# A fused transformer block: a four-step weight decode with ScalarE spreading the bytes, and the first half's low parts on VectorE

### Which function is being tuned?

```python
def dequant_nvfp4(W_packed, scales, block=32):
    low = W_packed & 15
    high = W_packed >> 4 & 15
    idx = jnp.stack([low, high], axis=-1).reshape(N, -1)
    vals = NVFP4_LUT[idx]      # 0, .5, 1, 1.5, 2, 3, 4, 6 and their negatives
    return (vals.reshape(N, K // block, block) * scales[:, :, None]).reshape(N, K)

h = layernorm(x) * (1 + ca) + sa
x = x + ga * attention(h)                       # 1024 x 256, causal
h = layernorm(x) * (1 + cb) + sb
gate, up = h @ Wg.T, h @ Wu.T                   # Wg, Wu: 2048 x 256
x = x + gb * ((gelu(gate) * up) @ Wd.T)         # Wd: 256 x 2048
```

### What was edited?

- ScalarE takes the low byte of each packed word, multiplies it by 2^9 + 2^21 and writes an int32 (`spread`), which puts the two codes where their magnitude bits belong in two fp16 halves. VectorE then needs four steps instead of seven: signs (mask and shift), magnitudes (mask and or), and the two multiplications by the scales. The packed words and the scales have a semaphore each.
- In the first half, VectorE makes the low parts of the weights from group 2 on and of all products; GpSimd makes the low parts of groups 0 and 1, then one rsqrt, and then waits for the second half.
- The decode steps are placed anew: five of them, not eight, before unit 0 beside those of groups 0 and 1, one for each of the units 0 to 2, then two for each unit.
- The two spread tiles take 3 KB more in each partition; `wo_hi` shares the space of `ga_t`.

```diff
@@ -41,6 +42,8 @@
 SCALE = float(1.0 / np.sqrt(np.float32(DC)))
 RSQRT_SEED = float(0x5F3759DF)
 FP16_BIAS = 2.0 ** 14
+SPREAD = float((1 << 9) + (1 << 21))
+MAGNITUDE, SIGN = 0x0E000E00, 0x10001000
 
 
 
...
@@ -58,10 +61,9 @@
 M_SA, M_CA, M_SB, M_CB, M_N = 0, 2, 4, 6, 8
 RING = 3
 N_LN1, N_LNC, N_LN2 = 0, 2, 4
-DECODE_STEPS = 7
+DECODE_STEPS = 4
 EARLY = 2
-POOL_UNITS = 2 * (GROUPS - 1)
-STEPS_AT_START = 8
+STEPS_AT_START = 5
 H0_BLOCK = 4
 H1_UNIT = 12
 
...
@@ -104,7 +106,7 @@
         gb_b = sb("gb_b", [P, D])
         wsum = sb("wsum", [DLAT, D])
         wo = sb("wo", [P, D])
-        wo_hi = sb("wo_hi", [P, D], F32R)
+        wo_hi = ga_t[:, 0, :].bitcast(F32R)
         WOS = sb("WOS", [P, OW], F32R)
         wc_mean = sb("wc_mean", [P, KT])
         wcc = sb("wcc", [P, KT, DC])
...
@@ -137,7 +139,7 @@
         OS = sb("OS", [P, HALF], F32R)
         H = sb("H", [P, 2, 2, 2, HALF], F32R)
 
-        dec_a = sb("dec_a", [P, WORDS], I32)
+        dec_a = sb("dec_a", [P, 2, WORDS], I32)
         dec_b = sb("dec_b", [P, WORDS], I32)
         WS = sb("WS", [P, 2, 2, 2, 3, 2 * P], F32R)
 
...
@@ -281,6 +288,16 @@
 
             return (Y, Y + 1) if isinstance(n, int) and n == 1 else (GATE, UP)
 
+        def low_gu(engine, G, par, g):
+            engine.wait_ge(wgu_hi, G + 1)
+            engine.tensor_tensor(WS[:, par, 1, :, 0:2, :], wgroup(g)[:, :, 0:2, :],
+                                 WS[:, par, 0, :, 0:2, :].bitcast(F32), ALU.subtract).then_inc(wgu_lo, 1)
+
+        def low_d(engine, G, par, g):
+            engine.wait_ge(wd_hi, G + 1)
+            engine.tensor_tensor(WS[:, par, 1, :, 2, :], wgroup(g)[:, :, 2, :],
+                                 WS[:, par, 0, :, 2, :].bitcast(F32), ALU.subtract).then_inc(wd_lo, 1)
+
         block = ctx.enter_context(nc.Block())
 
 
...
@@ -293,11 +310,11 @@
             sp.dma_start(wmod_sb[:, :, 2 * D:], wmod_d[:, :, 2 * D:]).then_inc(wmod_in[1], 16)
             sp.dma_start(rope_sb[:], rope).then_inc(rope_in, 16)
             for g in range(GROUPS):
-                sp.dma_start(wbuf[:, g, 0, :].bitcast(I32), packed[g]).then_inc(grp_in[g], 16)
+                sp.dma_start(wbuf[:, g, 0, :].bitcast(I32), packed[g]).then_inc(bits_in[g], 16)
 
                 sp.dma_start(wbuf[:, g, 1, :],
                              scales[g].unsqueeze(1).to_broadcast([P // REP, REP, WORDS])
-                             ).then_inc(grp_in[g], 16)
+                             ).then_inc(scale_in[g], 16)
             for i in range(0, TILES, 2):
                 sp.wait_ge(y_ready, i + 2)
                 sp.dma_start(out_d[:, i:i + 2, :], xres[:, i:i + 2, :]).then_inc(out_done, 16)
...
@@ -375,6 +392,14 @@
                 act.wait_ge(h_full, 2 + e + 1)
                 act.activation(H[:, 1, 0, e, :], hfull[:, e, :], ACT.Copy).then_inc(h_hi, 1)
 
+            def spread(g):
+
+                act.wait_ge(bits_in[g], 16)
+                if g >= 2:
+                    act.wait_ge(spread_used, g - 1)
+                low_bytes = wbuf[:, g, 0, :].bitcast(U8)[:, ::4]
+                act.activation(dec_a[:, g % 2, :], low_bytes, ACT.Copy, scale=SPREAD).then_inc(spread_done, 1)
+
             def split_gu(G, g, static=True):
                 if static and G < GROUPS:
                     act.wait_ge(dec_done, G + 1)
...
@@ -404,11 +429,14 @@
                 act.activation(IS[:, b, 0, :], inter[:, b, :], ACT.Copy).then_inc(i_hi, 1)
 
             norm1_out(0)
+            spread(0)
             v_high(0)
             qk_high(0)
+            spread(1)
             norm1_out(1)
             max_rows(0)
             exps(0, 0, HT)
+            spread(2)
             out_high(0)
             v_high(1)
             split_gu(0, 0)
...
@@ -416,6 +444,7 @@
             qk_high(1)
             act.wait_ge(gb_done, 1)
             act.activation(gb_b[:], bank(3, D), ACT.Copy).then_inc(gb_out, 1)
+            spread(3)
             max_rows(1)
             exps(1, 0, H0_BLOCK)
             stage_h0()
...
@@ -436,6 +465,8 @@
                     split_d(G, G % GROUPS)
                 if n in (H1_UNIT, H1_UNIT + 1):
                     stage_h1(n - H1_UNIT)
+                if n % 2 == 0 and 4 <= n // 2 + 3 < GROUPS:
+                    spread(n // 2 + 3)
             with act.Fori(0, 3) as it:
                 for j in range(4):
                     k = 2 + j // 2
...
@@ -490,36 +521,20 @@
             add_bias(0)
             rsqrt(N_LNC + 1)
             add_bias(1)
-            def low_gu(G, par, g):
-                pool.wait_ge(wgu_hi, G + 1)
-                pool.tensor_tensor(WS[:, par, 1, :, 0:2, :], wgroup(g)[:, :, 0:2, :],
-                                   WS[:, par, 0, :, 0:2, :].bitcast(F32), ALU.subtract).then_inc(wgu_lo, 1)
-
-            def low_d(G, par, g):
-                pool.wait_ge(wd_hi, G + 1)
-                pool.tensor_tensor(WS[:, par, 1, :, 2, :], wgroup(g)[:, :, 2, :],
-                                   WS[:, par, 0, :, 2, :].bitcast(F32), ALU.subtract).then_inc(wd_lo, 1)
-
-            low_gu(0, 0, 0)
-            low_d(0, 0, 0)
+            low_gu(pool, 0, 0, 0)
+            low_d(pool, 0, 0, 0)
             rsqrt(N_LN2)
             for b in range(1, 2 * HT, 2):
                 probs_low(pool, 1, b, b + 1)
-            low_gu(1, 1, 1)
-            low_d(1, 1, 1)
-            for n in range(POOL_UNITS):
-                G = n // 2 + 1
-                if n % 2 == 0 and G > 1:
-                    low_gu(G, G % 2, G)
-                inter_low(pool, n, n % 2, n >= 2)
-                if n % 2 and G > 1:
-                    low_d(G, G % 2, G)
-                if n == 3:
-                    rsqrt(N_LN2 + 1)
+            low_gu(pool, 1, 1, 1)
+            low_d(pool, 1, 1, 1)
+            rsqrt(N_LN2 + 1)
+            pool.wait_ge(wgu_lo, GROUPS)
+            pool.wait_ge(wd_lo, GROUPS)
             with pool.Fori(0, GROUPS // 2) as it:
                 for par in range(2):
-                    low_gu(2 * it + (GROUPS + par), par, 2 * it + par)
-                    low_d(2 * it + (GROUPS + par), par, 2 * it + par)
+                    low_gu(pool, 2 * it + (GROUPS + par), par, 2 * it + par)
+                    low_d(pool, 2 * it + (GROUPS + par), par, 2 * it + par)
 
 
         @block.vector
...
@@ -658,34 +673,26 @@
 
             def decode(g, first=0, last=DECODE_STEPS):
 
-                bits = wbuf[:, g, 0, :].bitcast(I32)
-                vals = dec_a[:].bitcast(F16).rearrange("p (n e) -> p n e", e=2)
+                vals = dec_b[:].bitcast(F16).rearrange("p (n e) -> p n e", e=2)
                 if first == 0:
-                    dve.wait_ge(grp_in[g], 32)
+                    dve.wait_ge(spread_done, g + 1)
                     if g:
                         dve.wait_ge(dec_done, g)
                 for s in range(first, last):
-                    if s:
-                        dve.wait_ge(chain, steps[0])
-                    steps[0] += s < DECODE_STEPS - 1
-
                     if s == 0:
-                        dve.tensor_scalar(dec_a[:], bits, 0xFF, None, ALU.bitwise_and).then_inc(chain, 1)
+                        dve.tensor_scalar(dec_b[:], dec_a[:, g % 2, :], SIGN, 3, ALU.bitwise_and,
+                                          ALU.logical_shift_left).then_inc(sign_done, 1)
                     elif s == 1:
-                        dve.tensor_scalar(dec_b[:], dec_a[:], 4097.0, None, ALU.mult).then_inc(chain, 1)
+                        dve.wait_ge(sign_done, g + 1)
+                        dve.scalar_tensor_tensor(dec_b[:], dec_a[:, g % 2, :], MAGNITUDE, dec_b[:],
+                                                 ALU.bitwise_and, ALU.bitwise_or).then_inc(spread_used, 1)
                     elif s == 2:
-                        dve.tensor_scalar(dec_a[:], dec_b[:], 0x70007, 9, ALU.bitwise_and,
-                                          ALU.logical_shift_left).then_inc(chain, 1)
-                    elif s == 3:
-                        dve.tensor_scalar(dec_b[:], dec_b[:], 0x80008, 12, ALU.bitwise_and,
-                                          ALU.logical_shift_left).then_inc(chain, 1)
-                    elif s == 4:
-                        dve.tensor_tensor(dec_a[:], dec_a[:], dec_b[:], ALU.bitwise_or).then_inc(chain, 1)
-
-                    elif s == 5:
+                        dve.wait_ge(spread_used, g + 1)
+                        dve.wait_ge(scale_in[g], 16)
                         dve.scalar_tensor_tensor(wbuf[:, g, 0, :], vals[:, :, 0], FP16_BIAS, wbuf[:, g, 1, :],
-                                                 ALU.mult, ALU.mult).then_inc(chain, 1)
+                                                 ALU.mult, ALU.mult).then_inc(scale_used, 1)
                     else:
+                        dve.wait_ge(scale_used, g + 1)
                         dve.scalar_tensor_tensor(wbuf[:, g, 1, :], vals[:, :, 1], FP16_BIAS, wbuf[:, g, 1, :],
                                                  ALU.mult, ALU.mult).then_inc(dec_done, 1)
 
...
```

(54 more changed lines are left out.)

### What does the profiler show before the change?

The page is one execution under the profiler, slowest core; times in us unless marked ns, Lnnn a source line. Parts: engine busy times, 40 slices in busy tenths (PEclk is TensorE's granted clock), DMA queues, the critical chain, the costliest instruction groups (busy, mean ns, idle before and its releaser), DMA issues. The chain is left out here.

```text
span 236.0 us, 3087 instructions
## 1 busy us (share of the span) xinstructions
PE 200.2 (85%) x1064; PEld 159.2 (67%) x1064; DVE 162.0 (69%) x265; ACT 84.9 (36%) x143; POOL 105.7 (45%) x78
## 2 busy tenths in 40 slices
PE   7797896997679575977786969997989999999992
PEld 2483584754458355766675858886769888888991
DVE  1676978779799999999999991259583333333334
ACT  2100405151757231415160507743614535525230
POOL 4430418060517563665775928646235256236200
PEclk9979975699999999999999799999999999999997
DMA  6999765200000000000000000000020000000002
GB/s 193 342 288 212 201 202 178 99 3 0 0 0 1 0 3 0 1 0 0 1 3 0 0 0 3 0 0 0 0 92 0 3 0 0 0 0 0 3 0 89
DMA packets 5645, 11.31 MB, mean 48 GB/s; under 512 B 544, under 2 KB 2752, under 8 KB 5632
## 3 DMA queue, kind: packets, MB, share of 16 engines
q1 hardware_dynamic: 5216, 10.82, 15.5%
q10 hardware_dynamic: 416, 0.33, 0.6%
HBM read 10.09 MB, written 1.05 MB: 47 GB/s over the span
## 5 line engine op out<-in xcount | busy, mean ns | idle before, releaser
L853 PE MATMUL ps<-H,WS 128*128 128x512 f32 x384 | 97.2, 397 | 18.9 <-DVE wmod_sb L707 16.7
L853 PEld LDWEIGHTS ps<-H,WS 128*128 128x128 f32 x384 | 69.6, 189 | 36.9 <-DVE wmod_sb L707 21.0
L853 PEld LDWEIGHTS ps<-WS,IS 128*128 128x128 f32 x384 | 50.9, 194 | 4.2 <-issue 2.1
L853 PE MATMUL ps<-WS,IS 128*128 128x256 f32 x384 | 52.2, 287 | 1.5 <-DVE wmod_sb L707 1.3
L404 ACT ACTIVATE IS<-wmod_sb 128x512 fp32r<-128x512 f32 x32 | 20.2, 632 | 85.3 <-DVE wmod_sb L707 52.0
L495 POOL TENSOR_TENSOR WS<-wbuf,WS 128x1024 fp32r<-128x1024 f32 x16 | 40.4, 2526 | 8.9 <-ACT WS L385 8.9
L500 POOL TENSOR_TENSOR WS<-wbuf,WS 128x512 fp32r<-128x512 f32 x16 | 22.9, 1433 | 39.8 <-ACT WS L392 39.8
L707 DVE TENSOR_TENSOR wmod_sb<-ps,wmod_sb 128x512 f32<-128x512 f32 x32 | 22.0, 687 | 26.6 <-PE ps L853 22.2
L277 POOL TENSOR_TENSOR IS<-wmod_sb,IS 128x512 fp32r<-128x512 f32 x14 | 20.7, 1479 | 27.8 <-ACT IS L404 25.6
L277 DVE TENSOR_TENSOR IS<-wmod_sb,IS 128x512 fp32r<-128x512 f32 x18 | 12.8, 710 | 24.9 <-ACT IS L404 24.2
L398 ACT ACTIVATE wmod_sb<-ps 128x512 f32<-128x512 f32 x32 | 18.8, 586 | 6.4 <-PE ps L853 6.4
(11 more groups left out here) (117 smaller groups left out, 215.3 us busy)
## 6 DMA issues: line engine op xcount, KB each, us to landing
wbuf<-packed SPq DMA_DIRECT2D x8, 384.0 KB
wbuf<-scales SPq DMA_DIRECT2D x8, 384.0 KB
xres<-x SPq DMA_DIRECT2D x2, 512.0 KB, 6.2
wmod_sb<-wmod SPq DMA_DIRECT2D x1, 1024.0 KB, 10.5
out<-xres SPq DMA_DIRECT2D x4, 256.0 KB, 2.2
wmod_sb<-wmod SPq DMA_DIRECT2D x1, 512.0 KB, 6.6
rope_sb<-rope SPq DMA_DIRECT2D x1, 512.0 KB, 11.1
cst<-consts SPq DMA_DIRECT2D x1, 322.0 KB, 4.9
```

The lines of the kernel that those rows point to most:

```text
L853: return pe.matmul(o, lhsT, rhs, start=start, stop=stop)
```

### How long did it take before?

| | before |
|---|---|
| time, median of 3 runs (lowest to highest) | 239.03 us (237.35 to 239.88) |
| span of the profiled execution | 236.0 us |
| TensorE matmul busy | 200.2 us (85%) |
| VectorE busy | 162.0 us (69%) |
| ScalarE busy | 84.9 us (36%) |
| GpSimd busy | 105.7 us (45%) |

### What did the forecast say?

VectorE, stretched by GpSimd, was taken to bound the first half's feed-forward; 9 to 10 us less from unit 0 to 12 and 4 to 6 us before it gave 239 - 14 = 225 us, range 219 to 231.

### What happened to the run time?

Faster: a run takes 9.0% less time than it did.

The changed kernel takes 217.16 us (216.74 to 218.30, 4 runs) against 239.45 us (237.35 to 239.89, 4 runs) for the kernel before: a ratio of 0.910, 95% interval 0.905 to 0.915.

What follows compares the result with a forecast made beforehand.

Steps and rivals of the forecast that it cites:

- VectorE was the limit: First half's feed-forward: VectorE, not TensorE, is the limit, busy 23.45 of 24 us between 96 and 120 us.
- GpSimd's work stretched its steps: First half: GpSimd's low parts running beside VectorE stretch its instructions; the same decode step takes 3.05 or 0.96 us.
- GpSimd's leaving: First half's feed-forward: with GpSimd taken away there, VectorE should run at its short durations.
- the dropped steps: Unit 0 to 12 keeps 19 decode steps (16.3 us); before unit 0 VectorE drops four or five.
- the size of the first half's gain: Unit 0 to unit 12: 53 to 55 us against 63.5 us, 9 to 10 us less.
- the sum for unit 0 to unit 12: First half: VectorE 50 us, TensorE 49 us, both in lockstep with small waits 53 to 55 us.
- VectorE's 50 us: Unit 0 to 12: products and low parts 16.6, decode steps 16.3, weight low parts 10, residuals and norms about 7 us.
- The lockstep allowance of 3 to 5 us: Unit 0 to unit 12: VectorE and TensorE in lockstep, with small waits, should take 53 to 55 us.
- the part ahead of unit 0: Before unit 0: VectorE drops four or five steps, so the first product should come 4 to 6 us earlier.
- The second half was to stay as it was: Second half of the kernel: stays, with no gain or loss forecast.

### Why was the prediction too careful, and where it was right?

**The main cause.** Between the first and the thirteenth unit of the first half, VectorE set the pace before the change, and after it no longer does. VectorE's busy time there fell from 59.7 to 44.9 us and the time from the one product to the other from 63.5 to 47.4 us, which is 16.2 of the 20.5 us that the profiled spans differ by. By recorded durations, 62.7 us of VectorE's work before, about 22 us of stretching and 8.4 us of fifteen dropped decode steps (0.56 us each) went, and 17.8 us of low parts came, which leaves about 50 us. TensorE's idle time fell from 14.5 to 2.6 us. TensorE, which had waited up to 2.55 us in a unit for VectorE's product, now works without a gap from 95 us on, at 4.18 us per unit.

**Right: VectorE was the limit, and GpSimd's work stretched its steps.** The forecast said so from a decode step that took 3.05 us with GpSimd at work and 0.96 us without. About 22 of the 59.7 us were such stretching: with the low parts moved and the seven steps kept, all decode steps had their short durations (the stretched or step 0.96 us in place of 2.40, a one-input step 0.56 in place of 1.35). With idle GpSimd subtractions put into the changed kernel, which nobody waits for, VectorE's busy time rose from 44.9 to 64.4 us and the time from 217.16 to 235.51 us; with idle memsets in their place, about as long, it was 215.04 us. So for the steps with two SBUF inputs it is not that GpSimd works, nor that its results are waited for, but that it reads SBUF. The Trainium skill says this on the page "SBUF — State Buffer", in "Who interferes with whom": a VectorE instruction with two SBUF inputs contends with a GpSimd instruction that reads SBUF, and not with one that only writes. These two runs agree, with 1.37 us beside the subtractions against 0.69 us beside the memsets for the product's low part. Steps with two SBUF inputs account for 10.0 of the 22 us; the other 11.8 us lay on steps with one SBUF input, such as one of 2.53 us in place of 0.56. They were short too once GpSimd's low parts were gone, but what in GpSimd's work holds them up is not shown: memsets lengthened some of them as well (norms 406 to 610 ns).

**Right in kind, incomplete in weight: which half of the change pays.** The forecast put the gain on GpSimd's leaving and counted the dropped steps as part of a sum. Each half was run by itself: the four-step decode alone took 220.04 us, with its steps still stretched to 2 us; the moved low parts alone took 229.68 us. Against 239.10 us for the kernel before on that chip these are 19.1 and 9.4 us, and the whole change is 22.3 us. So most of the gain can be had from the shorter decode alone. The two do not add up, since both take load off the same engine, and what goes below TensorE's pace brings nothing more. The stretching had to go for the moved low parts to fit on VectorE: with the reads back beside them the time was 235.51 us.

**Wrong: the size of the first half's gain, 16.2 us in place of 9 to 10.** The step that failed is the sum for unit 0 to unit 12: VectorE 50 us, TensorE 12 x 4.1 = 49 us, and 53 to 55 us for both together with small waits (in lockstep). It measured 47.4 us, for three reasons.
- VectorE's 50 us were sums of recorded durations. Counted that way the records give about 50 us after the change too, so the count of the work was right, but neighbours overlap: an instruction recorded as 0.68 us is followed by the next one 0.60 us after its start. The busy time is 44.9 us.
- TensorE does not do 12 whole units between those two products. At the first product it already has gate and up of units 0 and 1 and the gate of unit 2 behind it, and the down products follow two units later: 10.5 gate-and-up runs at 2.74 us and 10 down runs at 1.44 us are 43.2 us; with the attention's output and the transposes it is busy 44.8 us.
- The lockstep allowance of 3 to 5 us had no row behind it. VectorE was idle 2.5 us and TensorE 2.6 us of the 47.4.

**Slightly too high: the part ahead of unit 0.** The first product came 3.8 us earlier, against 4 to 6 forecast for "four or five" dropped steps. By the code nine decode steps are dropped ahead of it (22 to 13), so each brought less than the forecast's 1 us or more. The three right before the product brought 1.7 us (10.1 us from 70.66 to 80.77 before, 8.4 us from 68.58 to 77.00 after), and stretching stayed there: GpSimd still makes the low parts of group 1, and a scale step takes 3.16 us at 72 us as one took 3.03 us before. The second half was to stay as it was, and it did: 91.7 us before, 91.2 us after, from the product of unit 12 to the end.

### What carries over to other kernels?

When VectorE is full, compare the longest with the shortest duration of one instruction form, and look for GpSimd beside the long ones: work that was moved to GpSimd to relieve VectorE can cost VectorE more than doing it itself, here 18 us of low parts against 22 us of stretching. Count a gain only down to the pace of the next engine, and take a stretch's load from its busy time rather than from a sum of single records. Two measures that relieve the same engine don't add: measure each alone before keeping both.

### What was not expected of the hardware?

- GpSimd memsets, 35.9 us of them in 48.3 us, left VectorE's two-input steps at 0.69 and 0.95 us and the whole kernel at 215.04 us, while 38.0 us of subtractions cost 19.5 us of VectorE's time. Of one-input instructions the norms grew by half (406 to 610 ns) under the memsets.
- The holding up goes both ways: the 512-column subtraction on GpSimd took 1.3 us alone and 2.02 us beside decode steps.
- The product with one input in PSUM and one in SBUF was 676 to 694 ns in the run with idle subtractions as in the others, whatever GpSimd did.
